# A selective-scan layer with feed-forward on 8 cores: one fused VectorE operation, statistics spread over several scan gaps, and a new order on GpSimd

## The diff under test

`softplus_rest_of_u`, on GpSimd two operations for tiles above 1 (`u - 1`, then `- e`), becomes one `scalar_tensor_tensor` on VectorE, after the scan of slot 1. The five small operations of the first norm's statistics stood together after the scan of slot 0; they are now made one step earlier for the following tile, in three parts after the scans of slots 5, 6 and 7. The sum x1 and its statistics, together after the scan of slot 14, are spread over slots 13, 14 and 15. B's first remainder on VectorE moves from slot 12 to slot 13, and the output projection (`MIX`) one slot ahead. On GpSimd the first norm's root (`root_of_x`) moves from ahead of softplus to the end of the preceding step, `rest_of_delta` goes ahead of the second carry, and `rest_of_dx` ahead of the third. The load of the next x is issued earlier in SyncE's order.

```diff
-    STATS_X, NORM_X, TURN_X, SCALE_X = 0, 2, 7, 8
-    PROJECT, B_REST, B_MIDDLE, B_LAST, SUM_DT, TAKE_T = 13, 12, 15, 15, 15, 15
+    FIRST_STATS_X, STATS_X, NORM_X, TURN_X, SCALE_X = 0, (5, 6, 7), 2, 7, 8
+    REST_U = 1
+    PROJECT, B_REST, B_MIDDLE, B_LAST, SUM_DT, TAKE_T = 13, 13, 15, 15, 15, 15
...
-    MIX, ADD_X = (14, 15), 14
+    MIX, ADD_X = (13, 14), (13, 14, 15)
...
-        def softplus_rest_of_u(eng, st):
-
-            eng.wait_ge(*st.of(u_made, OLD))
-            eng.tensor_scalar(sp_c[:, :, :], sp_u[:, :, :], -1.0, None, ALU.add).then_inc(softplus_steps.handle, 1)
+        def softplus_rest_of_u(dve, st):
+
+            dve.wait_ge(*st.of(u_made, OLD))
+            dve.wait_ge(*st.of(softplus_steps, OLD - 1, 4))
+            dve.scalar_tensor_tensor(sp_c[:, :, :], sp_u[:, :, :], -1.0, sp_e[:, :, :], ALU.add, ALU.subtract)\
+               .then_inc(softplus_steps.handle, 1)
...
-            eng.wait_ge(*st.of(softplus_steps, OLD, 1))
-            eng.tensor_tensor(sp_c[:, :, :], sp_c[:, :, :], sp_e[:, :, :], ALU.subtract)\
-               .then_inc(softplus_steps.handle, 1)
...
         # SyncE
                 load_delta(st, 1, 0)
+                if is_tile(r + LEAD + 1):
+                    next_x(st)
                 load_b(st, 0)
                 load_dx(st, 0)
                 load_delta(st, 1, 1)
-                if is_tile(r + LEAD + 1):
-                    next_x(st)
...
         # VectorE, prepare
-                if r < 0 and is_tile(r + OLD):
-
-                    if slot == LN_U:
+                if is_tile(r + OLD):
+                    if slot == (LN_U if r < 0 else REST_U):
                         softplus_rest_of_u(dve, st)
-                    if slot == RECIP_U:
+                    if r < 0 and slot == RECIP_U:
                         softplus_sum(dve, st)
...
+                if slot == FIRST_STATS_X and r <= 0:
+                    for part in range(3):
+                        stats_of_x(st, LEAD, part)
+                for part in range(3):
+                    if slot == STATS_X[part] and r >= 0 and is_tile(r + LEAD + 1):
+                        stats_of_x(st, LEAD + 1, part)
...
+            def stats_of_x(st, tile, part):
+
+                if part == 0:
+                    dve.wait_ge(*st.of(x_loaded, tile))
+                    dve.bn_stats(stats[:, 0, :], x_in[:, :]).then_inc(stats_made.handle, 1)
+                if part == 1:
+                    dve.wait_ge(*st.of(stats_made, tile, 1))
+                    dve.bn_aggr(moments[:, 0, :], stats[:, 0, :]).then_inc(stats_made.handle, 1)
+                    dve.wait_ge(*st.of(stats_made, tile, 2))
+                    dve.tensor_scalar(rstd[:, 0, 0:1], moments[:, 0, 1:2], EPS, None, ALU.add)\
+                       .then_inc(stats_made.handle, 1)
+                if part == 2:
+                    dve.wait_ge(*st.of(stats_made, tile, 3))
+                    dve.reciprocal(x_rec[:, :], rstd[:, 0, 0:1]).then_inc(stats_made.handle, 1)
+                    dve.wait_ge(*st.of(stats_made, tile, 4))
+                    dve.tensor_scalar(rstd[:, 0, 1:2], x_rec[:, :], moments[:, 0, 1:2], EPS, ALU.mult, ALU.add)\
+                       .then_inc(stats_made.handle, 1)
+
+            def add_x(st, part):
+
+                if part == 0:
                     dve.wait_ge(*st.of(mixed, -1))
                     dve.wait_ge(*st.of(res_loaded, -1))
                     dve.tensor_tensor(x1_of(st, -1)[:, :], post_of(st, -1)[:, 0:D], x_res[:, :], ALU.add)\
                        .then_inc(x1_steps.handle, 1)
+                if part == 1:
                     dve.wait_ge(*st.of(x1_steps, -1, 1))
                     dve.bn_stats(stats[:, 2, :], x1_of(st, -1)[:, :]).then_inc(x1_steps.handle, 1)
+                if part == 2:
                     dve.wait_ge(*st.of(x1_steps, -1, 2))
                     dve.bn_aggr(moments[:, 2, :], stats[:, 2, :]).then_inc(x1_steps.handle, 1)
...
         # GpSimd
+            def root_of_x(st, tile):
+
+                pool.wait_ge(*st.of(stats_made, tile))
+                pool.tensor_tensor(rstd[:, 1, :], rstd[:, 0, :], minus_half[:, :], ALU.pow)\
+                    .then_inc(rstd_made.handle, 1)
+                pool.wait_ge(*st.of(rstd_made, tile))
+                pool.wait_ge(*st.of(x_turned, tile - 1))
+                pool.tensor_scalar(root_diag[:, :], ident[:, :], rstd[:, 1, 1:2], None, ALU.mult)\
+                    .then_inc(root_placed.handle, 1)
...
-                if new:
-                    pool.wait_ge(*st.of(stats_made, LEAD))
...
+                if new and r <= 0:
+                    root_of_x(st, LEAD)
...
                 if old and r >= 0:
-                    softplus_rest_of_u(pool, st)
                     softplus_sum(pool, st)
                 carry(st, 0, 0)
-                carry(st, 0, 1)
                 if old:
                     rest_of_delta(pool, st)
+                carry(st, 0, 1)
...
-                carry(st, 1, 0)
                 if old:
                     rest_of_dx(pool, st)
+                carry(st, 1, 0)
+                if r >= 0 and is_tile(r + LEAD + 1):
+                    root_of_x(st, LEAD + 1)
                 carry(st, 1, 1)
```

More of the change, by code:

```diff
@@ L236, in build @@
         r_made = sig("r_made")
-        softplus_steps = sig("softplus_steps", 6)
+        softplus_steps = sig("softplus_steps", 5)
         delta_cast = sig("delta_cast")
@@ L302, in mix_slot @@
             return MIX[h] if st.r < TILES else LAST_MIX
-        def add_x_slot(st):
-            return ADD_X if st.r < TILES else LAST_MIX
         def post_of(st, tile):
@@ L359, in softplus_sum @@
             eng.wait_ge(*st.of(r_made, OLD))
+            eng.wait_ge(*st.of(softplus_steps, OLD, 1))
+            eng.tensor_tensor(sp_c[:, :, :], sp_c[:, :, :], sp_r[:, :, :], ALU.mult).then_inc(softplus_steps.handle, 1)
             eng.wait_ge(*st.of(softplus_steps, OLD, 2))
-            eng.tensor_tensor(sp_c[:, :, :], sp_c[:, :, :], sp_r[:, :, :], ALU.mult).then_inc(softplus_steps.handle, 1)
-            eng.wait_ge(*st.of(softplus_steps, OLD, 3))
             eng.tensor_tensor(sp_c[:, :, :], sp_ln[:, :, :], sp_c[:, :, :], ALU.subtract)\
                .then_inc(softplus_steps.handle, 1)
+            eng.wait_ge(*st.of(softplus_steps, OLD, 3))
+            eng.tensor_tensor(sp_t[:, :, :], sp_t[:, :, :], sp_c[:, :, :], ALU.add).then_inc(softplus_steps.handle, 1)
             eng.wait_ge(*st.of(softplus_steps, OLD, 4))
-            eng.tensor_tensor(sp_t[:, :, :], sp_t[:, :, :], sp_c[:, :, :], ALU.add).then_inc(softplus_steps.handle, 1)
-            eng.wait_ge(*st.of(softplus_steps, OLD, 5))
             eng.tensor_tensor(sp_e[:, :, :], sp_t[:, :, :], xn_t[:, (st.r + OLD) % 2, :, :], ALU.mult)\
@@ L842, in prepare @@
                     if slot == (dx_slot(st) + 1 if first_of_all(st) else DELTA_FIRST):
-                        act.wait_ge(*st.of(softplus_steps, OLD, 5))
+                        act.wait_ge(*st.of(softplus_steps, OLD, 4))
                         act.wait_ge(*st.of(delta_written, OLD - 1))
@@ L1058, in prepare @@
                                       both_blocks(1), ALU.subtract).then_inc(b_last.handle, 1)
-            def finish(st, slot):
-                r = st.r
-                if slot == add_x_slot(st) and is_tile(r - 1):
+            def stats_of_x(st, tile, part):
[16 more added lines that the diff above has]
+                if part == 0:
                     dve.wait_ge(*st.of(mixed, -1))
@@ L1074, in finish @@
                        .then_inc(x1_steps.handle, 1)
+            def finish(st, slot):
+                r = st.r
+                for part in range(3):
+                    if slot == (ADD_X[part] if r < TILES else LAST_MIX) and is_tile(r - 1):
+                        add_x(st, part)
                 if not is_tile(r - 2):
```

## What the kernel has to compute

```python
# x: (32, 512, 256); _layernorm is over the last axis, eps 1e-5
def mamba(x):                                     # called on _layernorm(x)
    xn = layernorm(x) * ln_w + ln_b               # a second normalisation inside
    proj = xn @ w_xproj                           # 256 -> 64 + 64 + 64
    dtr, B_ssm, C_ssm = proj[..., :64], proj[..., 64:128], proj[..., 128:]
    delta = softplus(dtr @ w_dt + b_dt)
    A = -exp(A_log)                               # (256, 64)
    def step(h, inp):                             # h: (B, 256, 64), over 512 tokens
        dt, bt, xt, ct = inp
        h = exp(dt[..., None] * A) * h + (dt * xt)[..., None] * bt[:, None, :]
        return h, einsum('bdn,bn->bd', h, ct)
    y = scan(step, 0, ...)
    return (y + x * Dp) @ w_out

def ffn(x):                                       # called on _layernorm of the sum
    s = x @ Win + bin_                            # 256 -> 64
    h = relu(s[..., None] * W1 + b1)              # 64 x 16
    return (sum(h * W2, -1) + b2) @ Wout + bout   # 64 -> 256

x = x + mamba(layernorm(x))
x = x + ffn(layernorm(x))
```

## Where the time went without the edit

| | |
|---|---|
| median of 3 runs | 792.68 us (792.26 to 793.89) |
| the profiled execution's own time | 792.61 us |
| its span on the slowest core | 790.8 us |
| busy in the span | DVE 697.4 us (88%), PE 662.9 (84%), ACT 657.2 (83%), POOL 541.2 (68%) |
| busy from 394.35 to 439.93 us (45.58 us) | DVE 42.22 us, ACT 41.52, PE 40.26, POOL 35.89 |

### Profiler output for the unedited kernel

How to read it: one execution, slowest core, us unless ns; L and a number is a source line. 1 busy time by engine, 2 the same in 40 slices (tenths; PEclk the granted TensorE clock), 3 DMA queues, 4 the chain that set the end, 5 groups by cost and what they waited for, 6 DMA issues and landing times.

```text
span 790.8 us, 16970 instructions; the slowest of 8 cores (786.5 to 790.8 us)
## 1 busy us (share of the span) xinstructions
PE 662.9 (84%) x6560; PEld 346.0 (44%) x6560; DVE 697.4 (88%) x587; ACT 657.2 (83%) x990; POOL 541.2 (68%) x334
## 2 busy tenths in 40 slices
PE   2267989898899989899898988989898989899895
PEld 2222444444444545344453544444444444444363
DVE  6449999989999998989899899999989999999991
ACT  3258989798989989798998989898898989798933
POOL 7619578795959789594968969595966959521310
PEclk9996999999999999999999999999999999999996
DMA  3332121222222222222221222221222122221000
GB/s 85 79 90 77 44 59 56 62 66 57 75 53 70 62 54 67 51 80 47 71 61 55 64 58 73 52 75 50 62 67 57 58 56 72 50 68 37 24 15 14
DMA packets 72145, 46.94 MB, mean 59 GB/s; under 512 B 56057, under 2 KB 62650, under 8 KB 71994
## 3 DMA queue, kind: packets, MB, share of 16 engines
q1 hardware_dynamic: 72066, 45.87, 21.1%
HBM read 34.11 MB, written 11.73 MB: 58 GB/s over the span
## 4 chain that ended last, share of the span: by engine, by line
POOL 45%; issue 18%; PE 15%; ACT 9%; DVE 6%; SPq 4%; DMA 3%; ACTq 0%; POOLq 0%; DVEq 0%
PE y_ps L642 6%; DVE state L969 5%; POOL sp_c L352 4%; POOL sp_c L363 4%; POOL sp_t L366 4%; POOL sp_c L361 4%; POOL rstd L1144 3%; POOL delta_parts_sb L380 3%; POOL sp_c L354 3%; POOL dx_parts_sb L388 3%; POOL x L1170 3%; POOL sp_t L375 3%; POOL root_diag L1148 3%; ACT decay L784 3%; PE input_ps L603 3%
## 5 line engine op out<-in xcount | busy, mean ns | idle before, releaser
L969 DVE TENSOR_TENSOR_SCAN state<-decay,state 128x1040 f32<-128x1040 f32 x256 | 612.7, 2426 | 30.8 <-POOL state L1111 17.0
L771 ACT ACTIVATE state<-input_ps 128x1024 f32<-128x1024 f32 x248 | 276.9, 1117 | 60.6 <-PE input_ps L603 57.1
L642 PE MATMUL y_ps<-state,c_cols 128*32 128x128 f32 x3968 | 281.2, 411 | 31.0 <-DVE y_tok L985 27.8
L784 ACT ACTIVATE decay<-exponent_ps 128x1024 f32<-128x1024 f32 x252 | 261.9, 1039 | 7.3 <-PE exponent_ps L584 6.4
L584 PE MATMUL exponent_ps<-delta_rows,a_rows 128*128 128x256 bf16 x1008 | 158.8, 282 | 41.7 <-ACT decay L784 28.8
L642 PEld LDWEIGHTS y_ps<-state,c_cols 128*32 128x32 f32 x3968 | 124.9, 120 | 117.2 <-issue 86.1
L603 PE MATMUL input_ps<-dx_rows,b_rows 128*128 128x512 bf16 x504 | 160.3, 401 | 0.3 <-ACT state L771 0.2
L584 PEld LDWEIGHTS exponent_ps<-delta_rows,a_rows 128*128 128x128 bf16 x1008 | 89.3, 101 | 117.4 <-ACT decay L784 84.7
L1111 POOL COPY state<-state 128x64 f32<-128x64 f32 x56 | 19.9, 372 | 135.5 <-DVE state L969 135.5
L603 PEld LDWEIGHTS input_ps<-dx_rows,b_rows 128*128 128x128 bf16 x504 | 29.3, 98 | 110.3 <-issue 84.6
L899 ACT ACTIVATE hidden<-post_ps,hidden_bias,per_row_sb 128x128 f32<-128x128 f32 x120 | 50.1, 494 | 1.3 <-PE post_ps L739 0.9
(11 more groups left out here) (131 smaller groups left out, 641.1 us busy)
## 6 DMA issues: line engine op xcount, KB each, us to landing
b_rows<-b_parts SPq DMA_DIRECT2D x128, 72.0 KB
dx_rows<-dx_parts SPq DMA_DIRECT2D x128, 72.0 KB
delta_rows<-delta_parts SPq DMA_DIRECT2D x256, 36.0 KB
b_parts<-b_parts_sb SPq DMA_DIRECT2D x64, 48.0 KB, 1.9
dx_parts<-dx_parts_sb SPq DMA_DIRECT2D x64, 48.0 KB, 2.0
delta_parts<-delta_parts_sb SPq DMA_DIRECT2D x32, 96.0 KB, 2.2
x_in<-in_x SPq DMA_DIRECT2D x16, 128.0 KB, 2.3
x_res<-in_x SPq DMA_DIRECT2D x16, 128.0 KB, 2.2
```

The lines of the kernel that those rows point to most:

```text
L642: last = mm(y_ps[32 * g:32 * g + 32, 0:P], c_cols[:, kp, t, :], state[:, kp, :, 1 + G * (2 * s + n) + g], start=(s == 0 and n == 0), stop= ...
L771: act.activation(state[:, (k + 1) % 2, :, 1 + 2 * G * s:1 + 2 * G * (s + 1)], filled[:, :].rearrange("p (t d) -> p d t", t=2 * G), ACT.Copy)\
L784: act.activation(decay[:, s % 4, :, 1:W], exponent_of(st, k, s)[:, :].rearrange("p (d t) -> p d t", t=TC), ACT.Exp).then_inc(decay_made.ha ...
L969: dve.tensor_tensor_scan(stretch, decay[:, s % 4, :, :].rearrange("p d t -> p (d t)"), stretch, 0.0, ALU.mult, ALU.add).then_inc(scanned.h ...
```

## Measured

The kernel now needs 2.4% less time.

| | before | after |
|---|---|---|
| median | 792.47 us (791.38 to 793.89, 4 runs) | 773.46 us (771.27 to 774.76, 4 runs) |
| profiled execution's own time | 792.61 us | 773.09 us |
| span on the slowest core | 790.8 us | 771.3 us |
| DVE / PE / ACT / POOL busy in the span | 697.4 / 662.9 / 657.2 / 541.2 us | 694.9 / 656.5 / 654.9 / 557.3 us |

The ratio is 0.9756 (95% interval 0.9728 to 0.9784): 19 us less. VectorE is busy for nearly as long as before, so the time came out of waits. These are the groups by line of VectorE in the kernel after, over the whole span, that answer to the earlier trace rows.

The account below looks back on a forecast made before the run. VectorE seemed to bound the step of about 45.6 us, with ScalarE as late up to scan 9. Terms 0.3 + 0.8 + 0.2 - 0.3 = 1.0 us a step, over some 13 steps 13 us, gave 780 us, range 768 to 790.

Parts of the forecast that it names:

- 0.3 ahead of scan 9: Before scan 9, VectorE could start that scan only some 0.2 to 0.5 us earlier; counted as 0.3 us a step.
- 0.7 behind it: From slot 10 on: 0.8 us for B's remainder plus 0.2 for splitting x1's statistics, minus 0.3 for GpSimd's root.
- The carry wait is worth little, since scan 9 then waits for ScalarE: Scan 8 starts 1.5 us late for GpSimd's carry, but ScalarE's decay lets scan 9 start only 0.2 to 0.5 us earlier.
- From slot 10 VectorE leads the step alone: From slot 10 to the step's end, VectorE alone sets the pace, so savings there count: 0.8 and 0.2 us, minus 0.3.
- B's remainder, 0.8 us a step: After slot 12, B's remainder on VectorE no longer waits for ScalarE's first B part, saving 0.8 us a step.
- A stretch of 0.3 us under GpSimd's later root: GpSimd's root, now running under scans 12 to 14, may stretch them by 0.3 us a step, a loss.
- The 0.2 us that the forecast put on splitting x1's statistics: In slots 13 to 15, splitting x1's statistics saves perhaps 0.2 us of dependent gaps a step, an estimate.
- The way to slower: Second half's carry, behind three GpSimd delta operations awaiting ScalarE's cast, makes scan 12 some 1.3 us late: about 797 us; slower 0.10.

## Afterwards

### Why the forecast held and two of its steps did not

The time came out at 773.46 us against 780 forecast, inside the range of 768 to 790. The direction was right, and so were the places of the two waits that went, GpSimd's carry ahead of scan 8 and B's cast after slot 12. Two steps on the way to the number were not. The forecast summed 1.0 us a step, 0.3 ahead of scan 9 and 0.7 behind it; in the finished kernel the two stretches shrank by 0.64 and 0.87 us. That the sum came so near is in part luck, since it added savings that hardly exist one by one.

**What made the gain.** Before, the step of some 45 us was held by two loops of about equal length through the same scans 9 to 15. One went from VectorE's copy of y at slot 0 through TensorE and ScalarE to the decay of slot 9, and on to the wait for B's cast after slot 12. The other went from the last carry through 22.5 us of GpSimd operations (one pause of 0.21 us) to the carry that scan 8 waits for and to the softplus sum that ScalarE's cast of delta needs. How equal they were shows at that cast: in 8 of 12 steps it began 0.03 us after GpSimd's sum, and ScalarE itself was free within some 0.3 us of that moment. The change shortened both loops. Relieving the first alone (B's remainder, output projection and x1's statistics in slots 12 to 15) gave 0.9919; relieving the second alone (fused operation, first norm's statistics and GpSimd's order) gave 0.9995; both gave 0.9756. Taking two of GpSimd's operations out of the chain on top of the first went from 0.9919 to 0.9789, although VectorE took over an operation in each of 14 steps and its scans stayed as stretched. In the finished kernel the sum is ready 5 us ahead of the cast.

**"The carry wait is worth little, since scan 9 then waits for ScalarE": true alone, wrong within the change.** With only the edits ahead of slot 12 the carry wait of 17.0 us disappeared, the waits for ScalarE's decay and for B's cast rose by 16.3 us, and the time was the same. The forecast took this from a wait of 0.25 us at scan 9, which came from one of the four steps in which a DMA had held TensorE up; in the usual step scan 9 did not wait, but its decay ended at 442.04 us, only some 0.1 us before the scan began, so the trade was there all the same. But added to the edits in slots 12 to 15 these same edits took the ratio from 0.9919 to 0.9756, about 1 us a step over 13 steps, where 0.2 to 0.5 was forecast. This is the step that failed.

**"From slot 10 VectorE leads the step alone": wrong.** GpSimd's chain ran in a loop through those scans. With the edits in slots 12 to 15 alone, ScalarE's cast waited for GpSimd in 8 steps, 0.3 to 0.6 us each, and the decay of slot 9 came no sooner after the copy of y (24.89 us in most steps, 24.88 before). The carry wait in front of scan 8 was the visible end of that loop; the forecast took it for slack under ScalarE.

**B's remainder, 0.8 us a step: right only with the rest.** The wait fell by 8.4 us (13.0 to 4.6). By itself the move brought 0.3%: scans 12 and 13 became neighbours and took 4.98 us instead of 4.53, and the carry wait stayed at 17.7 us. Put back in the finished kernel it cost about 1.2 points (ratio 0.987 against 0.9756).

**A stretch of 0.3 us under GpSimd's later root: the size was near, the cause another.** The rows that the forecast took it from show 0.3 us for each scan, which over three scans would have been 0.9 us. Scans 12 and 13 did take 4.96 us after, 0.4 more than undisturbed. In the kernel without the later root they took 4.97, though: it is the removed gap, and not the root, that lets GpSimd's operation on dx into them. Scans 14 and 15, with the root's second operation beside the first of them, took 2.31 and 2.30 us. From the end of y_out (after scan 11) to the end of the copy of y a typical step took 10.98 us after, and 10.80 with the root in its old place and the rest of slots 12 to 15 as after. The timelines put most of the difference elsewhere than in the scans: x1 starts 0.1 us after B's remainder has ended, at 398.76 us, when TensorE's output projection has ended (398.72 us), where in the other kernel it follows at once. The 0.2 us that the forecast put on splitting x1's statistics was measured by no run alone.

**The way to slower did not come up.** Scan 12 starts without a wait (at 393.59 us), and GpSimd's carry is not among the causes that the profile after gives for the scans' idle time, although `rest_of_delta` now stands ahead of the second carry.

**The fused operation itself.** It is named first in the change, and in the finished kernel it is worth nothing that can be measured: with the two operations back on GpSimd the ratio was 0.9762 (0.9738 to 0.9785). With the first norm's root out of the chain, the chain has room enough without it.

What stays open: whether the rest (0.9789 with the fused operation and slots 12 to 15, 0.9756 with everything) is a gain at all, as the intervals overlap (0.9767 to 0.9812, 0.9728 to 0.9784), and what of it would belong to the spread of the first norm's statistics, to GpSimd's order or to the earlier load of x. In one step of that kernel VectorE was busy for 43.35 of 44.13 us, in one of the finished kernel for 42.15 of 43.57, which fits fewer stretched scans; none of the three was tried by itself.

### What to carry to other kernels

Where several engines are over 80% busy (three here), look for more than one loop: follow each wait that ends at a scan back to where its chain began, and see whether it closes over the same work. A wait that another engine would inherit is worth nothing alone and may be worth most of its length once that other engine is relieved (here about 13 of 17 us), so edits that each measure near zero should be tried together before they are dropped. A gap between two long operations can be where a third engine's work runs out; close it, and that work stretches the long ones, so the gap's full time is not what comes back.

### What the runs showed of the hardware

**GpSimd beside the scans.** A GpSimd operation on 128x256 numbers took 0.73 us while VectorE waited (the product at 438.83 us before) and mostly 2.2 to 2.9 us beside scans, about one scan each; scans in a row without a small operation between them can go from 2.31 to about 2.6 us (10.42 us for four in the kernel before). The Trainium skill, page "SBUF — State Buffer", section "Who interferes with whom", says that a VectorE instruction with two SBUF inputs contends with a GpSimd instruction that reads SBUF, that the ports they share are an exclusive lock, and that the order of issue decides who waits. The trace agrees: the carry copy of 128x64 took 0.30 us in the gap at 462.01 us of the kernel before and 2.34 us at 423.22 us of the kernel after, beside scans. So beside a row of scans these GpSimd operations take about a scan each, whatever their size, and can take two: `x_ln` at 405.19 us after took 5.00 us, beside two scans that now had no small operations between them.

**TensorE's clock after the wait for y.** At slot 0 TensorE waited some 1.8 us for the copy of y in most steps before (1.83 in the row at 417.26 us). In 6 of 12 steps the granted clock of the next 3 us was 0.50 to 0.70, so it stood at its lower level of 1.2 GHz for part of them, and ScalarE took up the first scan input 2.2 us after the copy; in the others it stayed at 1.00, the 2.4 GHz, in five of them after a wait as long, and ScalarE began after 1.8 us. After, TensorE waits less there (10.2 us in all, 27.8 before), and in the 11 steps read the clock is 1.00 and ScalarE begins after 1.8 us. The busy time by stretch, with PEclk as the column behind the engines: two such stretches before, and one after.

```profile
279.80:282.80 3.00, 2.86 (x22) 1.30 (x22) 2.93 (x5) 0.74 (x1) 2.89 (x3) 0.54 0.22 50
417.10:420.10 3.00, 2.84 (x38) 1.53 (x38) 2.93 (x5) 1.14 (x2) 2.89 (x2) 1.00 0.22 49
```

```profile
404.60:407.60 3.00, 2.87 (x38) 1.52 (x38) 2.88 (x3) 2.45 (x5) 2.89 (x2) 1.00 0.28 64
```

The 0.4 us did not reach the scans. In three steps at the lower clock and four at the higher, those in which TensorE waited less than 1 us for the DMA of delta's rows, the decay of slot 9 ended 24.9 us after the copy, the same to 0.03 us: there the cast that waits for GpSimd's sum stood between. And with the edits in slots 12 to 15 alone the clock was 1.00 in all 12 such stretches, with a ratio of 0.9919, so the further gain to 0.9756 is not the clock's. No run changed the clock alone.
